# Attention with a mixture of experts: the 640 keys of query tile 4 as two products of 320 columns

## The chip, the cores and the metric

The kernel runs on one core of one Trainium2 chip, in one launch. The metric is the time of an execution on the device in microseconds (us); of several runs the median is given.

## The reference

The input x has 1024 tokens of 256 numbers, in float32. Attention with 16 heads of 128 numbers comes first, with a rotary embedding of q and k and a causal mask; then a layer norm over x plus its output; then a feed-forward part with 16 experts, of which each token takes two, and one shared expert; then a second layer norm. Only the scores of the attention are touched here.

```python
q, k, v = einsum('btm,hmd->bthd', x, w_aq), ...(w_ak), ...(w_av)
q, k = rope(q), rope(k)
s = einsum('bihd,bjhd->bhij', q, k) / 128
s = s - 1e30 * (i < j)
p = softmax(s, axis=-1)
r = einsum('bihd,hdm->bim', einsum('bhij,bjhd->bihd', p, v), w_ao)
x = layernorm(x + r)
x = layernorm(x + experts(x))
```

## The kernel before

**Tiles.** A query tile is 128 tokens, so a head has 8 of them (i = 0 to 7). Tile i sees the keys 0 to (i + 1) x 128: 128 columns of scores for tile 0, 640 for tile 4, 1024 for tile 7. The score tiles S_ps[0] and S_ps[1] alternate between query tiles. Each has 1024 columns of float32 in PSUM, which is two banks of 512 columns, and one product writes into one bank.

**A score.** q and k are each held as a high and a low part (QT[0], QT[1], KT[0], KT[1]), so a score is the sum of three products: high with high, high with low, low with high. The function scores (line 650) writes them for each span of up to 512 keys: lines 665 and 666 the first two for every span, line 668 the third for every span. Tile 4 has the spans 0 to 512 and 512 to 640, so its six products have 512, 512, 128, 128, 512 and 128 columns, in this order. The last one tells VectorE.

**Behind the scores.** VectorE (line 536) adds the causal mask, writes the result to probs and takes the row's maximum, in one instruction; ScalarE (line 447) takes the exponential with that maximum. Two steps on, TensorE transposes the tile (line 682), ScalarE copies the transposes out as a high part (line 438, into PT_full or PT_diag), VectorE subtracts that from them for the low part (line 549), and TensorE multiplies both by the values (lines 78 to 80, into O).

**The order of work.** attend_walk (line 113) goes through heads f and tiles i, and each engine has its step(f, p, fs, i) written out by hand; an engine does its steps strictly in that order, and semaphores hold it back where it needs another's work. Around the scores of tile i lie parts of the heads before and after: the projection of q and k of the next head at i = 0, 1, 3 and 7 (project, into C_ps or the second bank of a score tile), the values of later heads at i = 3 and 4 (values_of, into C_ps), the projection out of the head before at i = 0, 1, 4 and 5 (project_out, into O_ps, C_ps or S_ps[1]).

In step 4 TensorE does the scores of tile 4, the transposes of tile 2, a project-out, and a half of the values into C_ps. In step 5 it does the scores of tile 5, the transposes of tile 3 and a project-out into C_ps, which waits until VectorE has read the values there (values_lo, line 494). ScalarE reads those values in step 4 behind the exponential of tile 4 (line 414), and VectorE behind the maximum of tile 4, a subtraction and an addition to r_acc (line 503).

**The waits of tile 4.** Its scores wait for the maximum of tile 2, which frees S_ps[0], and for chunk_read: the projection of the next head's q lay in the second bank of S_ps[0] and has to be read first.

**Casts and POOL.** In step 2 VectorE rounds weights of the projections to their high part (line 517 for w_o, line 509 for q and k of the head after next). POOL (GpSimd) does the rotary embedding (lines 354 and 358) and subtracts for the low parts (line 339), each time behind a transfer that swaps the halves of a head (line 280).

Of the kernel before, what the change touches and what calls it, by code (L numbers as in the profile page):

```python
# [36 lines left out]
P = 128  # L37
# [6 lines left out]
W = 512  # L44
NW = T // W
GT = W // P
NE = E + NS
RAW = 2 * MC * F + M
NTILE = 2 * T // P + E - 1
# [110 lines left out]
def attention(nc, ctx, x, wq, wk, wv, wo, cos_t, sin_t, rows_in, x_place, r_store):  # L160
# [308 lines left out]
    @block.vector  # L469
    def _(dve):  # L470
        def high_first():

            dve.wait_ge(qk_in[0], 32)
            nc.vector.tensor_copy(w_qk[0][0][:], raw_qk[0][:]).then_inc(qk_hi, 1)

        high_first()
        for n in range(NW * MC):
            w, c = n // MC, n % MC
            dve.wait_ge(xT_hi, n + 1)
            nc.vector.tensor_tensor(xT[1][:, c, w * W:(w + 1) * W], S_ps[c][:, w * W:(w + 1) * W],  # L480
                                    xT[0][:, c, w * W:(w + 1) * W].bitcast(F32), ALU.subtract
                                    ).then_inc(xT_lo, 1)

        def read_qk(kind, bank, number):
            half, dst = int(kind[1]), rotated[KINDS.index(kind)]
            dve.wait_ge(flat_ready, number)
            need(dve, roped, number - 4)
            nc.vector.scalar_tensor_tensor(dst[:], bank, 1.0 / D if kind[0] == "q" else 1.0,
                                           cos[:, half * W:(half + 1) * W], ALU.mult, ALU.mult
                                           ).then_inc(cos_done, 1)  # L490

        def low_values(v, bank, slot, number):
            dve.wait_ge(values_hi, number)
            nc.vector.tensor_tensor(V[1][slot][:, 2 * v:2 * v + 2].rearrange("p a b -> p (a b)"), bank,
                                    V[0][slot][:, 2 * v:2 * v + 2].rearrange("p a b -> p (a b)").bitcast(F32),
                                    ALU.subtract).then_inc(values_lo, 1)

        def add_out(c, bank, number):

            dve.wait_ge(o_full, number)  # L500
            for a in range(2):
                t = 2 * c + a
                ins = nc.vector.scalar_tensor_tensor(r_acc[:, t], bank[:, a * M:(a + 1) * M], recip[:, t:t + 1],
                                                     r_acc[:, t], ALU.mult, ALU.add)
            ins.then_inc(o_added, 1)

        def high_qk(h, turn, slot):
            dve.wait_ge(qk_in[slot], 32 * (turn + 1))
            nc.vector.tensor_copy(w_qk[0][slot][:], raw_qk[slot][:]).then_inc(qk_hi, 1)

        def high_v(pair):
            dve.wait_ge(v_in, 32 * (pair + 1))
            nc.vector.tensor_copy(w_v[0][:], raw_v[:]).then_inc(v_hi, 1)

        def high_o(h, slot):
            dve.wait_ge(o_in, 16 * (h + 1))
            nc.vector.tensor_copy(w_o[0][slot][:], raw_o[:]).then_inc(o_w_hi, 1)

        def low_out(f, g):

            cols = slice(g * W, (g + 1) * W)
            dve.wait_ge(o_hi, 2 * f + g + 1)
            nc.vector.tensor_tensor(OT[1][:, cols], O_ps[:], OT[0][:, cols].bitcast(F32),
                                    ALU.subtract).then_inc(o_parted, 1)

        def reciprocals(f, g):
            dve.wait_ge(probs_ready, NT * f + GT * (g + 1))
            nc.vector.reciprocal(recip[:, g * GT:(g + 1) * GT], row_sum[:, g * GT:(g + 1) * GT]
                                 ).then_inc(recip_ready, 1)

        def step(f, p, fs, i):
            at = f if isinstance(f, int) else 1
            if at < H:
                dve.wait_ge(scores_full, NT * f + i + 1)
                w = (i + 1) * P
                nc.vector.tensor_tensor_reduce(out=probs[:, i % 4, 0:w], in0=S_ps[i % 2][:, 0:w],  # L536
                                               in1=mask[:, T - w:T], scale=-1.0, scalar=-MASKED,
                                               op0=ALU.add, op1=ALU.min, accum_out=neg_max[:, i:i + 1]
                                               ).then_inc(max_ready, 1)
            if i == 3 and at > 0:  # L540
                low_out(f - 1, 1)
            if i == 7:
                low_out(f, 0)
            qk, v, o = qk_at(f, i), v_at(f, fs, i), o_at(f, i)
            if turned_at(at, i):
                for k, part in TURNS[i]:
                    dve.wait_ge(turn_hi, turn_no(f, k))
                    hi, n = turned_place(0, (i - 2) % NT, part)
                    nc.vector.tensor_tensor(turned_place(1, (i - 2) % NT, part)[0],  # L549
                                            turn_ps[k % 2][:, 0:n * P].rearrange("p (a b) -> p a b", a=n),  # L550
                                            hi.bitcast(F32), ALU.subtract).then_inc(turn_lo, 1)
            if i == 1 and at > 0:
                reciprocals(f - 1, 1)
            if i == 5 and at < H:
                reciprocals(f, 0)
            if v and i == 3:
                low_values(v[0], C_ps[:], (fs // 2 + 1) % 2, v[1])
            if qk:
                read_qk(qk[0], qk_bank(i), qk[1])
            if o:  # L560

                dve.wait_ge(recip_ready, 2 * f - 1 + o[0] // 2)
                add_out(o[0], o_bank(i), o[1])
            if v and i == 4:
                low_values(v[0], C_ps[:], (fs // 2 + 1) % 2, v[1])
            if i == 0 and at == 0:

                dve.wait_ge(v_full, 4)
                high_v(1)
            if i == 6 and fs % 2 == 1 and at // 2 + 2 < H // 2:  # L570

                dve.wait_ge(v_full, 4 * p + 8)
                high_v(p + 2)
            if i == 2 and at < H:

                high_o(f, fs % 2)
            if i == 2 and at + 2 < H:

                high_qk(f + 2, p + 1, fs % 2)

        high_v(0)
        dve.wait_ge(tables_in[0], 32)
        for n in range(2):
            read_qk(KINDS[n], first_banks[n], n + 1)
        high_qk(1, 0, 1)
        for n in range(2):
            dve.wait_ge(swap_in[n], 32)
            nc.vector.tensor_tensor(swapped[n][:], swapped[n][:], sin[:, 0:W], ALU.mult).then_inc(sin_done, 1)
            dve.wait_ge(cos_done, n + 1)
            dve.wait_ge(sin_done, n + 1)  # L590
            nc.vector.tensor_tensor(rotated[n][:], rotated[n][:], swapped[n][:], ALU.add).then_inc(rope_sum, 1)
        dve.wait_ge(tables_in[1], 32)
        for n in range(2, 4):
            read_qk(KINDS[n], first_banks[n], n + 1)
        for v in range(4):
            low_values(v, first_banks[4 + v], 0, v + 1)
        dve.wait_ge(consts, 2)
        dve.wait_ge(zeroed, 2)
        attend_walk(dve, step)
        low_out(H - 1, 1)  # L600
        dve.wait_ge(recip_ready, 2 * H)
        add_out(2, C_ps[:], 4 * H - 1)
        add_out(3, S_ps[0][:, W:T], 4 * H)

    @block.tensor
    def _(pe):
# [43 lines left out]
        def scores(f, fs, i):  # L650
            s, w = fs % 2, (i + 1) * P
            need(pe, roped, 4 * f + (2 if i < GT else 4))
            need(pe, max_ready, NT * f + i - 1)

            if at_first(f, i):
                chunk_read(2 + 2 * i)
            if i in (GT, GT + 1):
                if not (isinstance(f, int) and f == H - 1):
                    chunk_read(rotation_no(f, "q0" if i == GT else "q1"))
                elif i == GT + 1:  # L660
                    pe.wait_ge(o_added, 4 * f - 2)
            q = [QT[a][s][:, i * P:(i + 1) * P] for a in range(2)]
            spans = [(a, min(a + W, w)) for a in range(0, w, W)]
            for a, b in spans:
                pe.matmul(S_ps[i % 2][:, a:b], q[0], KT[0][s][:, a:b], start=True, stop=False)  # L665
                pe.matmul(S_ps[i % 2][:, a:b], q[0], KT[1][s][:, a:b], start=False, stop=False)  # L666
            for a, b in spans:
                ins = pe.matmul(S_ps[i % 2][:, a:b], q[1], KT[0][s][:, a:b], start=False, stop=True)  # L668
            ins.then_inc(scores_full, 1)

        def turn_bank_free(f, k):
# [816 lines left out]
```

## Time and profile before

| what | us |
|---|---|
| median of 3 runs | 628.25 |
| lowest, highest of them | 626.5, 629.55 |
| the profiled execution, its own time | 629.11 |
| its span, first to last instruction | 627.1 |
| scores of tile 4, head 0 and head 15, start at | 36.84, 463.54 |
| last addition of the attention starts at | 490.0 |

The span is what the profile's times are measured in; the rest of the profiled execution's time lies around it. Head f begins some 29 us behind the head before it, up to head 12. Behind 490 us come the router and the experts.

### The profile page before, as it was taken

The numbers are of one execution on the slowest core, as the hardware profiler recorded it, in microseconds if no ns is written. First come the engines' busy times: TensorE is split into PE (matmuls) and PEld (weight loads), VectorE is DVE, ScalarE is ACT, GpSimd is POOL, SyncE is SP. The second block draws the span as 40 slices with busy tenths as digits, with TensorE's granted clock in tenths as the row PEclk, the third lists the DMA queues.
The fourth block names the chain that finished last, engine by engine and source line by source line (L and its number), as shares of the span: only waits on it lengthen the run. The fifth ranks groups of instructions, "written<-read, shape, count | busy, mean of one in ns | idle before, by whom it ended". The sixth has DMA issues, their size and how long they took to land. (4 is left out here: it accounts for less than half of the span.)

```text
span 627.1 us, 10624 instructions
## 1 busy us (share of the span) xinstructions
PE 550.5 (88%) x3403; PEld 488.2 (78%) x3403; DVE 439.0 (70%) x1056; ACT 372.2 (59%) x836; POOL 344.1 (55%) x305
## 2 busy tenths in 40 slices
PE   6699999999999999999999999999998286499920
PEld 5588888989888989888898888898887255389920
DVE  3756867786877668676867786776875777846646
ACT  3465757565756557575757575665854445457744
POOL 3785574748465846656484658575520106436652
PEclk9989999999999999999999999999998778779975
DMA  7413131422223131313232222312130327745443
GB/s 226 100 35 94 34 77 43 101 69 59 60 68 76 34 93 35 76 35 94 53 77 67 74 61 50 76 34 60 36 34 1 103 85 225 212 112 178 152 140 111
DMA packets 62212, 52.53 MB, mean 84 GB/s; under 512 B 14048, under 2 KB 51952, under 8 KB 62160
## 3 DMA queue, kind: packets, MB, share of 16 engines
q1 hardware_dynamic: 59360, 45.43, 28.1%
q0 software_dynamic: 2256, 6.17, 2.7%
q8 instruction: 29, 0.48, 0.3%
q10 hardware_dynamic: 544, 0.26, 0.1%
q14 instruction: 23, 0.19, 0.1%
HBM read 23.76 MB, written 11.30 MB: 56 GB/s over the span
## 5 line engine op out<-in xcount | busy, mean ns | idle before, releaser
L354 POOL TENSOR_TENSOR swapped<-swapped,x_place 128x512 f32<-128x512 f32 x62 | 80.4, 1296 | 127.6 <-DMA swapped<-flat 127.6
L438 ACT ACTIVATE PT_diag<-turn 128x128 fp32r<-128x128 f32 (+3 forms) x128 | 55.7, 436 | 101.2 <-PE turn L682 101.1
L549 DVE TENSOR_TENSOR PT_diag<-turn,PT_diag 128x128 fp32r<-128x128 f32 (+3 forms) x128 | 61.9, 484 | 73.3 <-ACT PT_diag L438 73.2
L447 ACT ACTIVATE probs<-probs,neg_max 128x128 f32<-128x128 f32 (+7 forms) x128 | 99.3, 776 | 16.9 <-DVE neg_max L536 15.1
L536 DVE CUSTOM_DVE_ANT_0 probs<-S,mask 128x128 f32<-128x128 f32 (+7 forms) x128 | 95.7, 748 | 9.8 <-PE S L668 9.8
L682 PE MATMUL turn<-ident_a,probs 128*128 128x128 f32 x576 | 88.5, 277 | 7.0 <-ACT probs L447 6.6
L358 POOL TENSOR_TENSOR rotated<-rotated,swapped 128x512 f32<-128x512 f32 x62 | 82.0, 1323 | 9.3 <-POOL swapped L354 0.5
L682 PEld LDWEIGHTS turn<-ident_a,probs 128*128 128x128 f32 x576 | 67.9, 142 | 16.3 <-ACT probs L447 8.8
L665 PE MATMUL S<-KT,QT 128*128 128x512 f32 (+1 forms) x192 | 67.8, 353 | 1.1 <-DVE neg_max L536 1.1
L666 PE MATMUL S<-KT,QT 128*128 128x512 f32 (+1 forms) x192 | 64.0, 346 | 0.0
L668 PE MATMUL S<-KT,QT 128*128 128x512 f32 (+1 forms) x192 | 56.1, 346 | 0.0
L339 POOL TENSOR_TENSOR KT<-rotated,KT 128x512 fp32r<-128x512 f32 x32 | 41.3, 1290 | 22.9 <-ACT KT L420 22.8
L438 ACT ACTIVATE PT_full<-turn 128x512 fp32r<-128x512 f32 x64 | 38.3, 598 | 23.6 <-PE turn L682 22.6
L549 DVE TENSOR_TENSOR PT_full<-turn,PT_full 128x512 fp32r<-128x512 f32 x64 | 43.9, 686 | 4.3 <-ACT PT_full L438 4.3
L982 POOL DMA_INDIRECT rows_out<-out_rows,targets x31 | 29.7, 959 | 31.1 <-ACT out_rows L1075 29.9
L339 POOL TENSOR_TENSOR QT<-rotated,QT 128x512 fp32r<-128x512 f32 x32 | 42.3, 1323 | 5.5 <-ACT QT L420 4.9
L665 PEld LDWEIGHTS S<-KT,QT 128*128 128x128 f32 x192 | 37.2, 194 | 5.5 <-POOL QT L339 1.4
L80 PE MATMUL O<-PT_diag,V 128*128 128x512 f32 (+3 forms) x128 | 41.4, 323 | 0.0
L79 PE MATMUL O<-PT_diag,V 128*128 128x512 f32 (+3 forms) x128 | 41.2, 322 | 0.0
L78 PE MATMUL O<-PT_diag,V 128*128 128x512 f32 (+3 forms) x128 | 40.8, 319 | 0.0
L666 PEld LDWEIGHTS S<-KT,QT 128*128 128x128 f32 x192 | 36.4, 189 | 4.2
L78 PE MATMUL C<-w_v,xT_hi 128*128 128x256 f32 x112 | 33.6, 300 | 4.6 <-POOL w_v L339 4.3
(258 smaller groups left out, 1623.3 us busy)
## 6 DMA issues: line engine op xcount, KB each, us to landing
swapped<-flat SPq DMA_DIRECT2D x128, 128.0 KB, 2.4
x_rows<-rows_in SPq DMA_DIRECT2D x31, 128.0 KB, 2.2
rows_in<-zero_row SPq DMA_DIRECT2D x15, 256.0 KB, 3.3
raw_v<-L_attn_w_av SPq DMA_DIRECT2D x16, 128.0 KB, 2.5
raw_o<-L_attn_w_ao SPq DMA_DIRECT2D x16, 128.0 KB, 2.6
raw<-L_ffn_Wu SPq DMA_DIRECT2D x16, 128.0 KB, 2.6
raw<-L_ffn_Wg SPq DMA_DIRECT2D x16, 128.0 KB, 2.9
raw<-L_ffn_Wd SPq DMA_DIRECT2D x16, 128.0 KB, 3.5
```

The lines of the kernel that those rows point to most:

```text
L78: eng.matmul(out, a[0], b[0], start=start, stop=False)
L339: nc.gpsimd.tensor_tensor(lo, raw, hi.bitcast(F32), ALU.subtract).then_inc(ready, 1)
L354: nc.gpsimd.tensor_tensor(swapped[slot][:], swapped[slot][:], sin[:, half * W:(half + 1) * W], ALU.mult).then_inc(sin_done, 1)
L358: nc.gpsimd.tensor_tensor(dst[:], dst[:], swapped[slot][:], ALU.add).then_inc(rope_sum, 1)
L438: nc.scalar.activation(out, turn_ps[k % 2][:, 0:n * P].rearrange("p (a b) -> p a b", a=n), ACT.Copy).then_inc(turn_hi, 1)
L447: nc.scalar.activation(probs[:, i % 4, 0:w], probs[:, i % 4, 0:w], ACT.Exp, scale=-1.0, bias=neg_max[:, i:i + 1], accum_out=row_sum[:, i:i ...
L536: nc.vector.tensor_tensor_reduce(out=probs[:, i % 4, 0:w], in0=S_ps[i % 2][:, 0:w], in1=mask[:, T - w:T], scale=-1.0, scalar=-MASKED, op0= ...
L549: nc.vector.tensor_tensor(turned_place(1, (i - 2) % NT, part)[0], turn_ps[k % 2][:, 0:n * P].rearrange("p (a b) -> p a b", a=n), hi.bitcas ...
L665: pe.matmul(S_ps[i % 2][:, a:b], q[0], KT[0][s][:, a:b], start=True, stop=False)
L666: pe.matmul(S_ps[i % 2][:, a:b], q[0], KT[1][s][:, a:b], start=False, stop=False)
L668: ins = pe.matmul(S_ps[i % 2][:, a:b], q[1], KT[0][s][:, a:b], start=False, stop=True)
L682: ins = pe.transpose(turn_ps[k % 2][:, a * P:(a + 1) * P], probs[:, tile % 4, kt * P:(kt + 1) * P], ident[:])
```

## The change

Of tile 4 alone (i = 4, GT in the code) the 640 keys are cut into two spans of 320. The first is written from column 0 of the first bank of S_ps[0], the second from column 0 of the second bank, that is from column 512 of the tile; columns 320 to 511 stay unused. The six products then have 320 columns each, in the same order. VectorE's instruction reads the score tile as two strips of 320 columns that lie 512 apart; its output and the mask stay a run of 640 columns each, written as two halves. All other tiles are as before.

```diff
 GT = W // P
+HALF = (GT + 1) * P // 2
...
                 w = (i + 1) * P
-                nc.vector.tensor_tensor_reduce(out=probs[:, i % 4, 0:w], in0=S_ps[i % 2][:, 0:w],
-                                               in1=mask[:, T - w:T], scale=-1.0, scalar=-MASKED,
+                out, got, masks = probs[:, i % 4, 0:w], S_ps[i % 2][:, 0:w], mask[:, T - w:T]
+                if i == GT:
+                    out, masks = (ap.rearrange("p (a b) -> p a b", a=2) for ap in (out, masks))
+                    got = S_ps[i % 2][:].rearrange("p (a b) -> p a b", a=2)[:, :, 0:HALF]
+                nc.vector.tensor_tensor_reduce(out=out, in0=got, in1=masks, scale=-1.0, scalar=-MASKED,
                                                op0=ALU.add, op1=ALU.min, accum_out=neg_max[:, i:i + 1]
                                                ).then_inc(max_ready, 1)
...
             q = [QT[a][s][:, i * P:(i + 1) * P] for a in range(2)]
-            spans = [(a, min(a + W, w)) for a in range(0, w, W)]
-            for a, b in spans:
-                pe.matmul(S_ps[i % 2][:, a:b], q[0], KT[0][s][:, a:b], start=True, stop=False)
-                pe.matmul(S_ps[i % 2][:, a:b], q[0], KT[1][s][:, a:b], start=False, stop=False)
-            for a, b in spans:
-                ins = pe.matmul(S_ps[i % 2][:, a:b], q[1], KT[0][s][:, a:b], start=False, stop=True)
+            spans = [(a, b, a) for a, b in ((a, min(a + W, w)) for a in range(0, w, W))]
+            if i == GT:
+                spans = [(0, HALF, 0), (HALF, 2 * HALF, W)]
+            for a, b, to in spans:
+                out = S_ps[i % 2][:, to:to + b - a]
+                pe.matmul(out, q[0], KT[0][s][:, a:b], start=True, stop=False)
+                pe.matmul(out, q[0], KT[1][s][:, a:b], start=False, stop=False)
+            for a, b, to in spans:
+                ins = pe.matmul(S_ps[i % 2][:, to:to + b - a], q[1], KT[0][s][:, a:b], start=False, stop=True)
             ins.then_inc(scores_full, 1)
```

## Rows read from the trace of the kernel before

**Rows 1.** The page's granted clock in 40 slices; a window of the attention, by engine.
```profile
PEclk9989999999999999999999999999998778779975
...
100.00:150.00 50.00, 49.41 (x310) 44.21 (x309) 35.93 (x84) 31.13 (x71) 30.93 (x26) 1.00 0.25 64
```

**Rows 2.** Timeline of TensorE, head 6, tile 4: start, duration, what.
```profile
209.75 0.39 PE L665 MATMUL S<-KT,QT 128*128 128x512 f32 x1
...
210.21 0.22 PE L665 MATMUL S<-KT,QT 128*128 128x128 f32 x1
...
210.38 0.51 PE L668 MATMUL S<-KT,QT 128*128 128x512 f32 x2
...
210.72 0.49 PE L682 MATMUL turn<-ident_a,probs 128*128 128x128 f32 x3
...
210.97 0.36 PE L78 MATMUL O<-w_o,OT 128*128 128x256 f32 x1
```

**Rows 3.** Timeline of TensorE, head 6: three products of 384, twelve of 256.
```profile
200.74 0.34 PE L665 MATMUL S<-KT,QT 128*128 128x384 f32 x1
...
201.26 0.39 PE L78 MATMUL O<-PT_full,V 128*128 128x512 f32 x1
...
211.76 0.28 PE L78 MATMUL C<-w_v,xT_hi 128*128 128x256 f32 x1
...
213.20 0.40 PE L665 MATMUL S<-KT,QT 128*128 128x512 f32 x1
```

**Rows 4.** Timeline, head 6, steps 4, 5 and 7: TensorE, ScalarE, VectorE (in brackets: idle before).
```profile
214.78 0.39 PE L78 MATMUL C<-w_o,OT 128*128 128x256 f32 x1
...
213.40 0.60 ACT L414 ACTIVATE V<-C 128x512 fp32r<-128x512 f32 x1 [0.44 <-PE C L80]
...
214.04 0.69 DVE L494 TENSOR_TENSOR V<-C,V 128x512 fp32r<-128x512 f32 x1 [0.77 <-ACT V L414]
...
220.85 1.23 DVE L536 CUSTOM_DVE_ANT_0 probs<-S,mask 128x1024 f32<-128x1024 f32 x1 [0.80 <-PE S L668]
```

**Rows 5.** Groups of VectorE by shape, 50 to 450 us: count, busy us, mean ns.
```profile
L549 DVE TENSOR_TENSOR PT_full<-turn,PT_full 128x512 fp32r<-128x512 f32 x55 | 37.8, 686 | 1.6 <-ACT PT_full L438 1.6
...
L523 DVE TENSOR_TENSOR OT<-O,OT 128x512 fp32r<-128x512 f32 x27 | 18.5, 684 | 0.2
...
L536 DVE CUSTOM_DVE_ANT_0 probs<-S,mask 128x640 f32<-128x640 f32 x14 | 11.4, 813 | 0.0
...
L536 DVE CUSTOM_DVE_ANT_0 probs<-S,mask 128x512 f32<-128x512 f32 x14 | 9.5, 676 | 0.0
```

**Rows 6.** Timeline, heads 4 and 5: tile 4 on TensorE; VectorE's cast, POOL.
```profile
151.13 0.39 PE L665 MATMUL S<-KT,QT 128*128 128x512 f32 x1
...
180.06 0.39 PE L665 MATMUL S<-KT,QT 128*128 128x512 f32 x1
...
178.12 1.52 DVE L509 CAST w_qk<-raw_qk 128x512 fp32r<-128x512 f32 x1
...
178.01 1.35 POOL L339 TENSOR_TENSOR QT<-rotated,QT 128x512 fp32r<-128x512 f32 x1
```

**Rows 7.** Timeline, head 9, step 2: the same cast and POOL.
```profile
294.55 0.41 DVE L509 CAST w_qk<-raw_qk 128x512 fp32r<-128x512 f32 x1
...
294.68 1.44 POOL L339 TENSOR_TENSOR QT<-rotated,QT 128x512 fp32r<-128x512 f32 x1 [0.20 <-ACT QT L420]
```

**Rows 8.** Timeline of TensorE, heads 14 and 15, behind the scores of tile 4.
```profile
442.67 0.28 PE L80 MATMUL O<-w_o,OT 128*128 128x256 f32 x1
...
442.87 0.47 PE L665 MATMUL S<-KT,QT 128*128 128x512 f32 x1
...
464.61 0.49 PE L682 MATMUL turn<-ident_a,probs 128*128 128x128 f32 x3
...
465.13 0.35 PE L78 MATMUL O<-w_o,OT 128*128 128x256 f32 x1
```

## The prediction, made before the result was known

> **What bounds the kernel now.** I read the page first. The granted clock of TensorE is 9 tenths or more in every slice of the attention but its first ones, so nothing there is to be won or lost by the clock unless TensorE falls idle [rows 1]. The windows by stage come next: in 100 to 150 us TensorE is busy for 49.41 of 50 us, at a granted clock of 1.00, the full of its two levels (2.4 GHz) [rows 1]. A busy TensorE is only a modelled end, however, so the timeline of one head decides, by the distances from one product's start to the next. I took head 6, whose tile 4 starts at 209.75, and looked for every distance that is longer than its shape asks. Two waits are left in a usual head, and what matters of each is who started the chain that TensorE waits for.
>
> In step 5 TensorE's project-out into C (214.78) waits for VectorE's part of the values (214.04 + 0.69). VectorE had been idle 0.77 us for ScalarE, and ScalarE 0.44 us for TensorE's own value products [rows 4]. At the start of the next head the transposes wait on a chain that begins with VectorE's maximum over tile 7, and VectorE had been idle 0.80 us for TensorE's scores [rows 4]. Both loops therefore begin at TensorE: if it comes earlier there, they come earlier with it. So TensorE's order of work sets the length of a usual head, and what is taken out of its stream is won.
>
> **The change, first TensorE's part.** Six products and six weight loads stay six; their columns stay 1,920. Before: three of 512 and three of 128 columns, from 209.75 to the first transpose at 210.72, 0.97 us [rows 2]. Of this the first two products of 128 take 0.17 (210.21 to 210.38), and the last pair, 512 and 128, takes 0.34 (210.38 to 210.72) [rows 2].
>
> After: six of 320, which no row shows. The nearest rows on either side: 12 products of 256 columns take 1.44 us (211.76 to 213.20), 0.120 each; three of 384 take 0.52 (200.74 to 201.26), 0.173 each [rows 3]. That bounds the six between 0.72 and 1.04 us, a gain of 0.25 or a loss of 0.07 per head. 320 lies midway, and I take 0.147 each, 0.88 for six. The gain is 0.97 - 0.88 = 0.09 us per head. A second way agrees: at the 0.45 ns per column that 384 columns show, 1,920 columns are 0.87 us, and the 0.10 us that the old order has over this stands at the short products: 0.17 for two where their columns ask 0.115, and 0.34 for the last pair where theirs ask 0.29.
>
> [...]
>
> **VectorE's part.** One instruction stays one; it reads two strips of 320 from two banks, instead of one run of 640 over the border of the same two banks. No row shows this instruction with strips. Nearest row: the subtraction that writes four strips of 128 (L549 to PT_full) takes 686 ns, and the one that writes a run of 512 (L523) 684 ns [rows 5]: strips cost 0.00. Upper bound: as if the second strip paid an instruction's fixed part again. From 512 to 640 columns the maximum grows by 137 ns [rows 5], 1.07 ns a column, so 685 of its 813 ns are columns and 0.13 us is fixed. Lower bound: a gain could only come from the border of the banks, but the 640 which cross it cost what the columns say, so 0. I take 0, and keep 0 to 0.13.
>
> What hides such a cost: the exponential of tile 4 comes that much later, and ScalarE has 0.44 us idle before it reads the values; 0.09 of this is used up by TensorE coming earlier, so 0.35 us covers it [rows 4]. Past that every ns would be on the path. The scores of tile 6 need this maximum too, but they stand two steps on.
>
> **The waits** are unchanged. The second bank of the tile was written before as well, after the same wait for the read of the projection that lies there; the tile is free for tile 6 after the same maximum. No DMA, no order of a queue changes, and SP and POOL get nothing new.
>
> **In how many of the 16 heads the 0.09 counts.** It is lost where TensorE, soon after step 4, waits for work that was late already.
>
> - Head 15: project-out starts 0.52 after the first of three transposes, at 465.13, where head 6 needs 0.25 (210.72 to 210.97): it waits for VectorE [rows 2, 8].
> - Head 14: the scores of tile 5 start 0.20 behind a product of 256 which takes 0.12, so 0.08 is waited there already [rows 8]. An earlier TensorE only waits longer.
> - Heads 5 and 11: here VectorE is late. Its cast at 178.12 takes 1.52 us while POOL works from 178.01, and in head 9, where it begins at 294.55 ahead of POOL's next instruction at 294.68, the same cast takes 0.41 [rows 6, 7]. Head 5 pays for it: from its tile 4 to the next head's it takes 209.75 - 180.06 = 29.69 us, against 180.06 - 151.13 = 28.93 for the head ahead of it, 0.76 more [rows 2, 6]. Head 11 repeats it.
>
> That leaves 12 heads: 12 x 0.09 = 1.08 us, say 1.1. Nothing behind the attention changes: that part starts when the attention has ended.
>
> **The sum.** The profiled execution took 629.11 us (span 627.1, 2.0 around it): 629.1 - 1.1 = 628.0. That execution is 0.86 above the median of the runs, 628.25, and on their scale it is 627.15, rounded to 627.1, or 0.2% faster. About 0.5%, 3.1 us, is what a measurement of this kernel can tell from no change; the three runs alone span 3.05 us.
>
> **The rivals,** on the scale of the median.
>
> 1. Only the columns count and the 0.10 us over them are not the short products' but come with the second bank, which stays: nothing won, 628.25. For it: the sum of columns is the same. Against it: the extra time stands at the two places where short products are. [...]
> 2. A product of 320 is nearer to the 256 rate of 0.120: the gain is up to 0.25 x 12 = 3.0 us, 625.2. Against it: 256 and 384 are both near 0.45 to 0.47 ns a column.
> 3. The collisions of VectorE's casts with POOL go away: heads 5 and 11 give back 0.76 and keep 0.09 each, 1.1 + 1.7 = 2.8 us, 625.4. For it: head 9 escapes by 0.13 us (294.55 against 294.68) [rows 7]. Against it: POOL starts afresh from a transfer behind step 4 in each head, so its distance to TensorE should stay.
> 4. Slower: the same collision strikes more heads. Place: the cast of a later head's weights in step 2, against POOL's subtraction. Price: 0.76 per head struck, and its 0.09. One more head leaves 0.3 us of gain; from two on the kernel is slower than before; five more make 4.25 - 1.1 = 3.2 us, 631.4. For and against as in 3; head 9 is the nearest.
> 5. Slower by the strips: VectorE needs twice the time per column for them, 0.69 us more (640 columns at the 1.07 ns above). Past the 0.44 us of idle, 0.25 is on the path in 12 heads, and all of it in the four that already wait: 3.0 + 2.8 = 5.8 us, 634.0. It decides from 0.35 us on. Against it: [rows 5].
>
> **Chances.** Forecast 0.52; rival 1 0.13; rival 2 0.08; rival 3 0.10; rival 4 0.12; rival 5 0.05. The forecast's own range, with 0.05 to 0.12 per head and the spread of a median of three, is 626.0 to 628.3. From 624.9 to 630.0 there lie the forecast, rivals 1 and 3, nearly all of rival 2, and rival 4 up to three heads; left out are rival 5, the rest of rival 4 and the spread of runs, some 0.15. Faster by over 0.5% (under 625.1): parts of rivals 2 and 3 and the spread of runs, 0.11. Slower by over 0.5% (over 631.4): rival 5 and the far part of rival 4, 0.07. Within: 0.82.
>
> **What would show it.** In the timeline of a usual head, six products of 320 spaced 0.147, and 0.88 us from the first to the first transpose; the maximum of tile 4 at 0.81 to 0.82; the distance from head to head 28.84 where it was 28.93; ScalarE's idle before the values 0.35 where it was 0.44. The prediction is wrong if the spacing is 0.160 or more, if the maximum grows by more than 0.35, if a head stays at 28.93 although its six products are shorter (a loop that doesn't begin at TensorE), or if the number of heads with a cast of 1.5 us is not two.

## The result and the profile after

| | before | changed |
|---|---|---|
| median, us (20 runs each) | 626.77 | 625.12 |
| lowest, highest | 624.57, 629.55 | 624.2, 626.74 |
| ratio, 95% interval | | 0.9974, 0.9965 to 0.9983 |
| the profiled execution, its span | 629.11, 627.1 | 625.16, 623.1 |

The changed kernel is 0.26% faster, 1.65 us by the medians, where 1.1 us was forecast. With 20 runs the median of the kernel before is 1.5 us under the one of the three runs that the forecast stood on. That is most of the 2.0 us by which 625.12 lies under the forecast's 627.1: it is outside the forecast's own range, 626.0 to 628.3, and inside the wide one, 624.9 to 630.0, near its lower end.

TensorE in head 6 of the changed kernel, as [rows 2] before (start, duration, what):

```profile
207.88 0.30 PE L672 MATMUL S<-KT,QT 128*128 128x320 f32 x1
208.03 0.31 PE L673 MATMUL S<-KT,QT 128*128 128x320 f32 x1
208.17 0.31 PE L672 MATMUL S<-KT,QT 128*128 128x320 f32 x1
208.32 0.31 PE L673 MATMUL S<-KT,QT 128*128 128x320 f32 x1
208.46 0.46 PE L675 MATMUL S<-KT,QT 128*128 128x320 f32 x2
208.76 0.49 PE L689 MATMUL turn<-ident_a,probs 128*128 128x128 f32 x3
```

The six products stand 0.14 to 0.15 apart (the last row is two of them) and take 0.88 us to the first transpose, where [rows 2] had 0.97. VectorE's group for tile 4 (count, busy us, mean ns), as [rows 5]:

```profile
L541 DVE CUSTOM_DVE_ANT_0 probs<-S,mask 128x640 f32<-128x640 f32 x14 | 11.4, 815 | 0.0
```

815 ns against 813: strips cost nothing that the spread of this mean, 813 to 816 over all profiles, would show. The loop of [rows 4] in head 7 of the changed kernel, ScalarE, VectorE and then TensorE (in brackets the idle time before):

```profile
240.28 0.60 ACT L415 ACTIVATE V<-C 128x512 fp32r<-128x512 f32 x1 [0.34 <-PE C L81]
...
240.91 0.69 DVE L495 TENSOR_TENSOR V<-C,V 128x512 fp32r<-128x512 f32 x1 [0.68 <-ACT V L415]
...
241.66 0.39 PE L79 MATMUL C<-w_o,OT 128*128 128x256 f32 x1
```

ScalarE waits 0.34 us for TensorE's values where it waited 0.44: TensorE comes 0.09 earlier and the loop with it. The starts of tile 4 in heads 4 to 6, and VectorE's late cast and POOL in head 5, as [rows 6]:

```profile
150.23 0.30 PE L672 MATMUL S<-KT,QT 128*128 128x320 f32 x1
...
179.06 0.30 PE L672 MATMUL S<-KT,QT 128*128 128x320 f32 x1
...
176.24 1.53 DVE L510 CAST w_qk<-raw_qk 128x512 fp32r<-128x512 f32 x1
...
177.45 1.48 POOL L340 TENSOR_TENSOR QT<-rotated,QT 128x512 fp32r<-128x512 f32 x1
```

A head takes 179.06 - 150.23 = 28.83, where it took 28.93, and head 5 takes the same (207.88 - 179.06 = 28.82) although its cast is as late as in [rows 6]. Heads 14 and 15, as [rows 8]:

```profile
438.91 0.28 PE L81 MATMUL O<-w_o,OT 128*128 128x256 f32 x1
439.43 0.47 PE L672 MATMUL S<-KT,QT 128*128 128x512 f32 x1 [0.24 <-DVE rotated L489]
...
461.06 0.49 PE L689 MATMUL turn<-ident_a,probs 128*128 128x128 f32 x3
461.69 0.36 PE L79 MATMUL O<-w_o,OT 128*128 128x256 f32 x1
```

Both waits are longer than before: 0.52 where 0.20 stood in head 14, 0.63 where 0.52 stood in head 15. TensorE's gain of these heads is lost there, and in this execution more than that: from tile 4 of head 14 to the one of head 15 it takes 23.0 us, where it took 22.76.

This pair of profiles shows more than the change. Its spans differ by 4.0 us. From tile 4 of head 1 to tile 4 of head 13 it is 348.89 us before and 345.93 after, 2.96 less, of which 12 x 0.10 is the distance of heads; the rest is that in the profile of before heads 5, 7 and 11 were held up, by 0.76, 0.22 and 0.79 us. The part behind the attention's last addition is 0.8 us shorter, and head 0 starts 0.6 earlier, with nothing changed in either. Heads 14 and 15 took 0.2 us more each, against this. The experiments take this apart.

### The profile page after: what moved, and what is told of

It reads as the page before. It is cut to its first block and busy times, and to the rows that moved or that the text cites. A ratio compares the mean times of both kernels' runs of the same rounds, so it can differ in the third digit from the quotient of the medians.

```text
span 623.1 us, 10624 instructions
## 1 busy us (share of the span) xinstructions
PE 546.4 (88%) x3403; PEld 486.9 (78%) x3403; DVE 434.3 (70%) x1056; ACT 371.9 (60%) x836; POOL 345.1 (55%) x305
## 3 DMA queue, kind: packets, MB, share of 16 engines
q1 hardware_dynamic: 59360, 45.43, 27.9%
## 5 line engine op out<-in xcount | busy, mean ns | idle before, releaser
L689 PEld LDWEIGHTS turn<-ident_a,probs 128*128 128x128 f32 x576 | 69.5, 142 | 14.9 <-ACT probs L448 8.5
L672 PE MATMUL S<-KT,QT 128*128 128x128 f32 (+2 forms) x192 | 67.7, 354 | 1.3 <-DVE neg_max L541 1.1
L673 PE MATMUL S<-KT,QT 128*128 128x128 f32 (+2 forms) x192 | 64.6, 342 | 0.0
L675 PE MATMUL S<-KT,QT 128*128 128x128 f32 (+2 forms) x192 | 55.5, 343 | 0.0
```

The lines of the kernel that those rows point to most:

```text
L672: pe.matmul(out, q[0], KT[0][s][:, a:b], start=True, stop=False)
L673: pe.matmul(out, q[0], KT[1][s][:, a:b], start=False, stop=False)
L675: ins = pe.matmul(S_ps[i % 2][:, to:to + b - a], q[1], KT[0][s][:, a:b], start=False, stop=True)
L689: ins = pe.transpose(turn_ps[k % 2][:, a * P:(a + 1) * P], probs[:, tile % 4, kt * P:(kt + 1) * P], ident[:])
```

## The experiments

The theory after the result: TensorE wins 0.09 to 0.10 us per head, because products of 128 columns cost more than their columns ask, in all heads but 0, 14 and 15; strips cost nothing; late casts come and go from execution to execution. The rivals: the layout in strips has a part in it; a product saved is won in every head; late casts belong to the kernel before, and the change removes them. Five kernels were executed once and are read for the distances in their profile alone: tile 5, the other order, the change in four heads, and the two with copies. The others have 12 runs each.

**TensorE's part alone.** The products of 320 stand side by side across the border of the banks, and VectorE reads one run.

```diff
-                    out, masks = (ap.rearrange("p (a b) -> p a b", a=2) for ap in (out, masks))
-                    got = S_ps[i % 2][:].rearrange("p (a b) -> p a b", a=2)[:, :, 0:HALF]
+                    got = S_ps[i % 2][:, W - HALF:W + HALF]
...
-                spans = [(0, HALF, 0), (HALF, 2 * HALF, W)]
+                spans = [(0, HALF, W - HALF), (HALF, 2 * HALF, W)]
```

> The two products of 320 columns lie side by side across the border of the banks (columns 192 to 831 of the tile), so VectorE reads one run of 640 again and only TensorE's part of the change is left. If the gain is TensorE's alone and strips cost nothing: six products in 0.88 us, the maximum of tile 4 at 0.81 us, and the time of the changed kernel, 0.26% under the kernel before (ratio 0.997 to 0.998). If the layout in strips is what gains or costs, the maximum differs from the 0.815 us it took in strips, and the ratio differs from 0.9974 by more than the interval.

Measured: the six products in 0.88 us, a head at 28.83, and VectorE's group:

```profile
L540 DVE CUSTOM_DVE_ANT_0 probs<-S,mask 128x640 f32<-128x640 f32 x14 | 11.4, 815 | 0.0
```

815 ns for a run as for strips, so the layout neither gains nor costs. The ratio was not as expected: 1.000 (0.9984 to 1.0015), although its profiled span is 623.5. So it was run again.

> Products of 320 side by side once more, since its first runs came out level with the kernel before although its heads take 28.83 us: if that was the spread of runs outside the heads, the ratio is 0.997 to 0.9985 here, beside that of the changed kernel. If it is 1.000 again, the layout costs something outside the heads.

Measured: 0.9986 (0.9969 to 1.0003), heads at 28.83 again. The first set is put down to the spread outside the heads, which the profiles bound but do not explain: from the start of the attention's last addition to the end of the span it is 135.3 us in the shortest and 137.1 in the longest of 14 profiled executions.

**Other lengths.** The 640 keys as 384 and 256, from column 128 on, in one run.

```diff
-                spans = [(0, HALF, 0), (HALF, 2 * HALF, W)]
+                spans = [(0, 3 * P, P), (3 * P, w, W)]
```

> The 640 keys of tile 4 as products of 384 and 256 columns, side by side across the border. If the cost before lay in the short products of 128: three at 0.173 and three at 0.120 us, 0.88 us for the six, the same as with 320, and ratio 0.997 to 0.998. If equal halves matter (each product next to one of its own length), the six take more than 0.92 us and the ratio is nearer to 1.

Measured, TensorE in head 8:

```profile
266.42 0.33 PE L671 MATMUL S<-KT,QT 128*128 128x384 f32 x1
266.59 0.34 PE L672 MATMUL S<-KT,QT 128*128 128x384 f32 x1
266.76 0.28 PE L671 MATMUL S<-KT,QT 128*128 128x256 f32 x1
266.88 0.28 PE L672 MATMUL S<-KT,QT 128*128 128x256 f32 x1
267.00 0.46 PE L674 MATMUL S<-KT,QT 128*128 128x384 f32 x2
267.30 0.49 PE L688 MATMUL turn<-ident_a,probs 128*128 128x128 f32 x3
```

0.88 us, 0.17 and 0.12 a product, and a head at 28.83; ratio 0.9987 (0.9972 to 1.0001), nearer to 1 than expected. Equal halves are not needed: it is enough that no product is short.

**A tile without short products.** The kernel before, with tile 5 as 384 and 384, from column 128 on (the instructions that use `off` are left out here).

```diff
+            if i == 5:
+                spans, off = [(0, 3 * P), (3 * P, w)], P
```

> The kernel before, with the 768 keys of tile 5 as two of 384 side by side across the border, in place of 512 and 256; tile 4 as before. If only products of 128 cost more than their columns, nothing is won: the six products of tile 5 take 1.03 to 1.06 us as now (1.05), a head 28.93. If equal halves or fewer columns in the first bank help, they take under 1.0 us and a head 28.85.

Measured, TensorE in head 6, tile 5:

```profile
213.05 0.34 PE L668 MATMUL S<-KT,QT 128*128 128x384 f32 x1
...
214.10 0.60 PE L685 MATMUL turn<-ident_a,probs 128*128 128x128 f32 x4
```

1.05 us for the six, as 512 and 256 take, and a head at 28.92. Nothing is won.

**The short products in another order.** The kernel before, with 512 and 128 in turn.

```diff
-            for a, b in spans:
-                pe.matmul(S_ps[i % 2][:, a:b], q[0], KT[0][s][:, a:b], start=True, stop=False)
-                pe.matmul(S_ps[i % 2][:, a:b], q[0], KT[1][s][:, a:b], start=False, stop=False)
-            for a, b in spans:
-                ins = pe.matmul(S_ps[i % 2][:, a:b], q[1], KT[0][s][:, a:b], start=False, stop=True)
+            thirds = ((0, 0, True, False), (0, 1, False, False), (1, 0, False, True))
+            order = [(x, n) for n in thirds for x in spans] if i == GT else (
+                [(x, n) for x in spans for n in thirds[:2]] + [(x, thirds[2]) for x in spans])
+            for (a, b), (n, m, first, last) in order:
+                ins = pe.matmul(S_ps[i % 2][:, a:b], q[n], KT[m][s][:, a:b], start=first, stop=last)
```

> The kernel before with 512 and 128 in tile 4, but the short product behind the long one each time (512, 128, 512, 128, 512, 128), so that two of 128 never follow each other. If a product of 128 costs 0.11 instead of 0.06 us because the next weights aren't ready behind it: it does so three times, 1.00 to 1.03 us for the six and a head at 28.96 to 28.99. If it costs more only behind another short one: 0.87 us, a head at 28.83, as with two of 320.

Measured, TensorE in head 8 (each row a merged stretch; the starts are those of the first, third and fifth product, and of the transposes):

```profile
267.88 0.45 PE L668 MATMUL S<-KT,QT 128*128 128x512 f32 x2
...
268.17 0.51 PE L668 MATMUL S<-KT,QT 128*128 128x512 f32 x2
...
268.51 0.51 PE L668 MATMUL S<-KT,QT 128*128 128x512 f32 x2
...
268.85 0.49 PE L682 MATMUL turn<-ident_a,probs 128*128 128x128 f32 x3
```

Neither expectation held: 0.97 us, the same as before. The first pair takes 0.29, what its columns ask, the second and third 0.34 each. The single records of the trace show where in a pair the time goes, by the distance from each product's start to the next one's: every 128 has 0.06, the first 512 has 0.227, and the two of 512 that stand behind a 128 have 0.284. In the order of the kernel before, the first 128 has 0.058, the second, which stands behind it, 0.112, and the 512 behind that 0.286. So in either order it is the product behind a short one that takes some 0.055 us more than its columns ask, whether it is short or long itself. This comes twice among the six, 0.11 in all; behind the third short one stand the transposes, which are 0.11 apart in the changed kernel too. A usual head took 28.89, 0.04 less than before though the six took the same; where that comes from stays open. Head 11, with two late casts, took 29.91.

**Heads in which nothing should be won.** The change in heads 5, 11, 14 and 15 alone.

```diff
-                if i == GT:
+                if i == GT and at in (5, 11, 14, 15):
...
-            if i == GT:
+            if i == GT and f in (5, 11, 14, 15):
```

> The change in heads 5, 11, 14 and 15 alone; the other heads keep 512 and 128. If what TensorE wins counts only where it is not waiting for late work soon after: heads 14 and 15 start and end as before (22.76 us from 14 to 15, 25.8 from 15 to the last addition), although their six products take 0.88; heads 5 and 11 take 28.83 where no cast is late and the others 28.93. If a product saved is won everywhere: 22.67 and 25.7.

Measured, TensorE in head 5 and 6 (tile 4), in head 14 and in head 15:

```profile
180.16 0.30 PE L672 MATMUL S<-KT,QT 128*128 128x320 f32 x1
...
209.00 0.39 PE L672 MATMUL S<-KT,QT 128*128 128x512 f32 x1
...
440.31 0.30 PE L672 MATMUL S<-KT,QT 128*128 128x320 f32 x1
...
463.13 0.39 PE L672 MATMUL S<-KT,QT 128*128 128x320 f32 x1
```

From 14 to 15 it is 22.82 us, no less than the 22.76 of the kernel before, and from there to the last addition 25.81, where the kernel before with moved casts (below) has 25.80, though both heads have products of 320: these two win nothing. Head 5 takes 28.84, so it does win when no cast holds it up; the heads without the change beside it take 28.93, and head 11, with a late cast, 29.81.

**How much VectorE the idle time covers.** The changed kernel, with a copy of 128 columns ahead of the maximum of tile 4, and with copies of 384 and 256 (shown here).

```diff
+                if i == GT:
+                    nc.vector.tensor_copy(probs[:, 0, 640:1024], S_ps[0][:, 0:384])
+                    nc.vector.tensor_copy(probs[:, 1, 768:1024], S_ps[0][:, 0:256])
```

> The changed kernel with one copy of 128 columns ahead of VectorE's maximum of tile 4, some 0.2 us of VectorE more per head, inside the 0.34 us of ScalarE's idle time. If that time covers it: a head stays at 28.83 us and ScalarE's idle before the values falls to 0.12 to 0.16. If each ns of VectorE counts: 29.0.

> The changed kernel with two copies of 384 and 256 columns ahead of VectorE's maximum of tile 4 (into unused columns), some 0.77 us of VectorE more per head. If 0.34 us of ScalarE's idle time is all that covers work of VectorE there: a head takes 28.83 + 0.77 - 0.34 = 29.2 to 29.3 us, ScalarE's idle before the values is gone, and the whole is 5 to 7 us longer. If VectorE's own 0.68 us of idle were what counts: 28.9. If VectorE is off the path altogether: 28.83.

Measured with the small copy: the maximum starts 0.20 us later, ScalarE's idle before the values falls from 0.34 to 0.14, and a usual head stays at 28.84. With the large ones, ScalarE in head 7:

```profile
244.12 0.83 ACT L448 ACTIVATE probs<-probs,neg_max 128x640 f32<-128x640 f32 x1 [1.19 <-DVE neg_max L544]
244.86 0.18 ACT L448 ACTIVATION_READ_ACCUMULATOR probs<-probs,neg_max 128x1 f32 x1
244.95 0.58 ACT L415 ACTIVATE V<-C 128x512 fp32r<-128x512 f32 x1
```

The maximum starts 0.80 later (2.233 us behind the first product, against 1.439), and a usual head takes 29.17, 0.34 more: 0.45 us is covered, not 0.34. The rows show 0.09 of the difference: the values start at 244.95, while the read of the accumulator ahead of them, from 244.86, is shown until 245.04. The idle time that a row shows is counted from that later end.

**Late casts taken out.** VectorE's two casts of step 2 are moved ahead of the subtraction before which VectorE idles 3.7 us, in the kernel before and in the changed one.

```diff
             qk, v, o = qk_at(f, i), v_at(f, fs, i), o_at(f, i)
+            if i == 2 and at < H:
+                high_o(f, fs % 2)
+            if i == 2 and at + 2 < H:
+                high_qk(f + 2, p + 1, fs % 2)
             if turned_at(at, i):
...
-            if i == 2 and at < H:
-                high_o(f, fs % 2)
-            if i == 2 and at + 2 < H:
-                high_qk(f + 2, p + 1, fs % 2)
```

> The kernel before, with VectorE's two casts of step 2 moved ahead of the subtraction for which VectorE waits 3.7 us there, so that they fall into that idle time; nothing else changes. If late casts (VectorE against POOL) cost the kernel before 0.8 us in each of some two heads and that is part of what the change gave: 1.0 to 1.8 us faster than before, ratio 0.997 to 0.9985, every head from 1 to 12 at 28.93 us. If collisions hardly ever cost anything outside the one profile: ratio 0.999 to 1.001. A loss would mean that POOL, held up by the casts at another place, matters.

> The changed kernel with the same two casts moved. If the change's gain is TensorE's 0.091 us alone, the ratio of this kernel to the one before with moved casts is 1.27 to 1.46 us (14 to 16 heads, since no head is late any more), or 0.20 to 0.23%; every head from 1 to 12 at 28.83 us. If the change gave some of its 1.6 us by shifting collisions, this kernel and the one before with moved casts lie nearer to each other than the changed kernel and the kernel before (0.26%). It should be the fastest of the four where collisions cost anything.

Measured: every head from 1 to 12 takes 28.93 in the first and 28.82 or 28.83 in the second, which has a cast of 1.51 us in head 9 that now costs nothing. Tile 4 of head 1 and of head 13, first in the kernel before with moved casts:

```profile
64.18 0.39 PE L663 MATMUL S<-KT,QT 128*128 128x512 f32 x1
...
411.38 0.39 PE L663 MATMUL S<-KT,QT 128*128 128x512 f32 x1
```

and in the changed kernel with moved casts:

```profile
64.36 0.30 PE L670 MATMUL S<-KT,QT 128*128 128x320 f32 x1
...
410.34 0.30 PE L670 MATMUL S<-KT,QT 128*128 128x320 f32 x1
```

347.20 against 345.98 us: 1.22 in 12 heads, 0.10 a head, with nothing else between them. This is the cleanest measure of the change. Head 13 gives another 0.10 (27.51 to 27.42 to the tile 4 of head 14), heads 14 and 15 nothing. The ratios of the whole were 0.9984 (0.9969 to 0.9998) and 0.9990 (0.9978 to 1.0003); that the second is not the faster was not expected, and the spread of the whole, around 1 us, is as large as what is looked for. No version was found that is clearly faster than the changed kernel.

**Both kernels once more.**

> The changed kernel once more, unaltered, with the kernel before on the same chip. If the gain is 0.1 us in 13 heads, 1.3 us, and late casts add what one execution happens to have of them: ratio 0.9965 to 0.9985. Heads 1 to 12 at 28.83 but for those with a late cast.

> The kernel before once more, unaltered: shows how far two sets of runs of one kernel differ (ratio 0.999 to 1.001), and whether late casts in heads 5 and 11 belong to the kernel or to one execution: heads at 28.93, and those with a cast of 1.5 us at 29.7. If they belong to the kernel, 5 and 11 are late again; if to the execution, others or none.

Measured: 0.9989 (0.9974 to 1.0005) for the changed kernel, a smaller gain than expected, and 1.0004 (0.9989 to 1.0019) for the one before. The changed kernel's heads 1 to 12 take 28.82 to 28.84 but for head 7, which takes 29.16 without a cast of 1.5 us. VectorE in head 5 of the kernel before, and tile 4 of heads 5 and 6:

```profile
177.85 0.28 DVE L517 CAST w_o<-raw_o 128x256 fp32r<-128x256 f32 x1
178.05 1.53 DVE L509 CAST w_qk<-raw_qk 128x512 fp32r<-128x512 f32 x1
...
180.87 0.39 PE L665 MATMUL S<-KT,QT 128*128 128x512 f32 x1
...
209.81 0.39 PE L665 MATMUL S<-KT,QT 128*128 128x512 f32 x1
```

The cast takes 1.53 us again, but the head takes 28.94, and head 11 has no late cast. In the profile of [rows 6] the cast ahead of it was long as well:

```profile
177.05 1.15 DVE L517 CAST w_o<-raw_o 128x256 fp32r<-128x256 f32 x1
```

This separates the heads that are held up from the others in all profiles where the casts stand in their old place. In five heads between 1 and 12 both casts are long (w_o 1.07 us or more, w_qk 1.51 or more), and these heads take some 0.75 to 1.2 us more than their neighbours. In seven the second cast alone takes 1.5 us: six take at most 0.04 more, one takes 0.23 more. Delays of 0.2 to 0.5 us in heads 3 and 7 of five profiles have no cast of w_qk of that length beside them; their cause stays open. So the 0.76 us do not come in every execution of the kernel, and the late cast of w_qk by itself does not bring them.

## Why the prediction was right, and where it was not

**The products.** Right: 0.147 per product of 320 and 0.88 for six, against 0.97. That the extra time belongs to the short products is shown by the split into 384 and 256 (the same gain) and by tile 5 (no short product, no gain). Rival 1, that only columns count, is refuted. The Trainium skill, page "TensorE: Matmul & The Clock Gate", section "Back-to-back issue gap", has N/2.4 + 2.5 ns for N columns as the gap of a single isolated product, an estimate of 56 ns for 128 columns. The first 128 agrees with that (0.058 us), the second one, behind a short one, does not (0.112). For a stream of weight loads and products the same section has some 81 ns at 128 columns and 131 at 512; the 512 here stand 0.23 us apart, and the measurement decides. The forecast placed the extra time at the short products; it stands at the products behind them, as the order in turn shows. What makes those wait was not isolated. The same page, section "LDWEIGHTS (loading the stationary operand)", has columns / 1.2 ns for a load of weights, an estimate of 107 ns for 128. The loads begin 0.11 us apart at the short products of head 6 before (210.21 and 210.32), but their rows show 0.19 us each, and no run here shows that it is the load that is waited for.

**The strips.** Right: 815 ns in strips and in a run. The cover was taken as 0.35 us and measured as 0.45; the size was off, by 0.09 for what the read of the accumulator overlaps, and it was not needed.

**The path.** Right in its mechanism: the two loops begin at TensorE, and a head became shorter by what TensorE saved, 0.10 (0.09 in the six products; the other 0.01 has no one place). The sum behind it missed in the step "heads 5 and 11": they were left out as late, but a second profile of the kernel before has head 5 at 28.94 with the same cast late and head 11 with none. The cause it named, the cast of w_qk beside POOL, is not enough: the cast of w_o ahead of it was long as well. One of the prediction's own signs of being wrong came true here: the profile after has a cast of 1.5 us in one of the heads 1 to 12 (head 5), not in two, and that head is not late. With heads 5 and 11, and without head 0, which takes from 27.5 to 27.9 us in these profiles and shows no clear gain, 13 heads win 0.10 each: 1.3 us, where 12 x 0.09 = 1.1 was forecast. Heads 14 and 15 lose it as forecast.

**The whole.** By the time alone, 625.12 lies nearer to rivals 2 and 3 (625.2 and 625.4) than to the forecast's 627.1; the distances in the heads, not the time, speak for the forecast, and that the time fell into the wide range owes something to that range's width. 1.3 us is 0.21%, inside the interval of the changed kernel (0.17 to 0.35%) and of its second set, whose centre is 0.11%. But all five other sets of kernels without a short product in tile 4 have their centre under 0.21%, at 0.00 to 0.14%, and the interval of one (the first with products side by side) leaves it out. So the gain is shown in the heads, and how much of it arrives at the end of the program is not settled. What the first set shows over 1.3 us is not proven to be anything: late casts in the executions of before are a cause that the profiles allow, up to 1.8 us in the one that was predicted from and none in the second.

**Rivals 3 and 4.** The collision is real. The cast and POOL hold each other up: in head 5 of the changed kernel the cast takes 1.53 us in place of 0.41 while POOL's addition runs from 176.15 to 177.48, and POOL's subtraction behind it takes 1.48 where others take 1.29. The Trainium skill, page "SBUF — State Buffer", section "Who interferes with whom", has it that a cast of VectorE in its two-port mode and POOL exclude one another for a whole instruction; the durations agree with it. Whether the change makes the delay rarer stays open, and with it a part of rival 3. Of the five profiles with the casts in their old place and products of 512 and 128 in most heads, three have heads with both casts long; of the seven without a short product in tile 4, only the one with the large copies. Of the runs of the kernel before 24 of 96 took over 627.5 us, of the kernels without a short product in tile 4 and with the casts in their old place 1 of 68, of the kernel before with moved casts none of 12. The gain of the heads explains a part of that, and late casts would explain the rest; no experiment separates the two. More such heads after the change, as rival 4 has it, show in no profile. Rivals 2 and 5 are refuted by 0.88 us and 815 ns.

## What to carry to other kernels

Where a stream of products ends in a remainder much shorter than the others, cut the whole evenly, or so that no piece is short: the sum of columns stays and the time of the short ones goes, here 0.09 us in 0.97. Before such a gain is counted, ask in each stage whether the wait that follows was started by the engine that gains; only then does it come earlier too. A delay that one profile shows should be seen in a second before it is put into a sum.

## What the runs showed of the hardware that was not expected

- A product that stands behind one of 128 columns takes some 0.055 us more than its columns ask: 0.112 in place of 0.058 for a 128, 0.285 in place of 0.227 for a 512. Behind one of 256 columns it is at most 0.01 more, in the split into 384 and 256.
- VectorE's maximum over 640 columns in PSUM takes 815 ns as one run across two banks and as two strips with a gap of 192 columns.
- ScalarE starts its next instruction 0.09 us before the read of its accumulator ends by the profile, so the idle time of a row understates what a delay may cost nothing: 0.34 shown, 0.45 measured.
- A head was held up by 0.75 us or more only where two casts of VectorE in a row were both long (1.07 us or more, where it can take 0.28, and 1.5 where it can take 0.41); the second alone cost at most 0.04 in six heads of seven.
